# Repacking attention sums by DMA in place of TensorE transposes, with the output projection two slots later

## The chip, the cores and the metric

One NeuronCore of one Trainium2 chip runs the whole program in one launch. The metric is device time of one execution in microseconds (us). Inside it TensorE, VectorE, ScalarE and GpSimd work from separate instruction queues that meet at semaphores; SP and ScalarE start plain transfers, GpSimd the indirect ones.

## The reference

A gated transformer block over 16 sequences (batches) of 512 rows of 256 columns, 16 heads of 16, a context of 64 rows per batch, and a mixture of 16 experts behind it. What matters here is the attention's output:

```python
y = jnp.einsum('bhqk,bhkd->bhqd', jax.nn.softmax(att, axis=-1), v)          # causal, over the sequence
y = y + jnp.einsum('bhqk,bhkd->bhqd', jax.nn.softmax(attc, axis=-1), vc)    # over the context
y = y.transpose(0, 2, 1, 3).reshape(x.shape[0], T, C)
return y @ Wp + bp
...
x = x + jnp.tanh(g_xattn[0]) * attention(layernorm(x), ctx_512, ...)
x = x + jnp.tanh(g_ffn[0]) * ffn(layernorm(x), ...)      # router, top 2 of 16 experts, plus a shared part
```

## The kernel before

The attention is written as a software pipeline over batches: a body of code for each engine runs as "pro", "first", 14 times "mid", "last" and "post". In a mid body three batches are in work: the previous one gets its output projection, its layer norm and its routing; the current one its scores, exponentials and products with the values; the next one its projections.

A body has two halves, c = 0 and 1, of eight heads each, and in each half 24 slots (k). In a slot TensorE computes one unit of transposed scores into one of three banks of ScalarE (line 1366), ScalarE takes the exponential (line 869), GpSimd clears the masked part (line 700), and beside it TensorE computes "sm" units, ordinary scores of which VectorE takes row maxima (line 1199); those go through one ring of three PSUM banks with everything else that VectorE empties. Ahead of each half stand four projections (line 1355) with six sm units among them. The tables `PREV_UNITS`, `ROUTE_STEPS` and `CUR_UNITS` say at which (half, slot) which other unit is put; every engine runs its list in this order.

Products with the values (lines 1412 and 1429) give sums that are not yet divided, transposed: for a group g of four heads, partition 32 j + d is column d of head j, and partition 32 j + 16 the sum of the exponentials. There are two of them per group, "x" (context) and "s" (sequence), and ScalarE copies each to `usum` (line 835). Then, for each of eight units per batch:

- TensorE transposes the sums in four pieces into a bank (`transpose_sums`, line 1345), two units at the end of each half and at the start of the second, two at slots 6 and 11 of the second half, and two at the start of the next body, behind the transposes of the inputs;
- VectorE inverts the sums of the exponentials (line 1214) and multiplies (line 1216), into `yc` for x and `y` for s;
- GpSimd adds yc to y (`add_cross`, line 707).

In the next body, at slots 1 and 2 of the first half, TensorE transposes y back (`transpose_output`, line 1463), VectorE copies it to `yT` (line 1221), and at slots 4 to 7 four output projections follow (line 1472), whose results VectorE adds to the residual rows `xr` (line 1227).

GpSimd's queue at the turn of a body holds, in this order: the last masks, `split_max(0, 1)` (maxima split into bf16 parts, line 675), scatters of routed rows (line 659), add_cross, the residual's bias (line 729), more scatters, and `low_parts` (line 712), the last part of the next batch's projections. When that is done, SP writes the parts to memory (line 443) and fills the stack of the next batch's queries and keys pair by pair (lines 456 and 461), which TensorE reads from the sm units of the second half's projections on (line 1400). `max_rows` on SP (lines 469 and 471) sends the transposed maxima (line 1326) through memory. In "last", SP loads the experts' weights (`load_weights`, lines 1695 and 1697), and in "post" TensorE has work of the shared expert beside the routing (`shared_units`; its `hole_gate` at slot 8 is line 2229).

## Time and profile before

| | |
|---|---|
| time, median of 3 runs | 1621.92 us (1615.42 to 1626.18) |
| the profiled execution | 1628.67 us, its span 1626.9 us |
| TensorE busy, share of the span | 92% |
| VectorE, GpSimd, ScalarE | 73%, 55%, 53% |
| mean granted clock of TensorE | 0.978 of full |

The span is the part of the execution that the profiler's records cover. Busy shares are means over the attention (to about 1180 us), the experts, and the shared part with the sum of all.

### The profile page before, as it was taken

The numbers are of one execution on the slowest core, as the hardware profiler recorded it, in microseconds if no ns is written. First come the engines' busy times: TensorE is split into PE (matmuls) and PEld (weight loads), VectorE is DVE, ScalarE is ACT, GpSimd is POOL, SyncE is SP. The second block draws the span as 40 slices with busy tenths as digits, with TensorE's granted clock in tenths as the row PEclk, the third lists the DMA queues.
The fourth block names the chain that finished last, engine by engine and source line by source line (L and its number), as shares of the span: only waits on it lengthen the run. The fifth ranks groups of instructions, "written<-read, shape, count | busy, mean of one in ns | idle before, by whom it ended". The sixth has DMA issues, their size and how long they took to land.

```text
span 1626.9 us, 35849 instructions
## 1 busy us (share of the span) xinstructions
PE 1500.2 (92%) x11219; PEld 952.9 (59%) x11219; DVE 1186.6 (73%) x3093; ACT 855.1 (53%) x1823; POOL 889.8 (55%) x1529
## 2 busy tenths in 40 slices
PE   4899999999999999999999999999989888888796
PEld 2456555555655555565555556555447777777564
DVE  5777787877778787877878787788545555554797
ACT  3365665666556666656666565565603323232555
POOL 2244556464655646465564746556544555655663
PEclk8999999999999999999999999999989999999999
DMA  6754544554554454556445555545735664444797
GB/s 167 195 135 124 159 150 138 171 160 138 155 161 141 138 171 136 163 149 175 131 148 177 150 153 147 166 125 161 225 137 160 212 209 142 148 145 129 235 316 251
DMA packets 190613, 268.30 MB, mean 165 GB/s; under 512 B 33048, under 2 KB 136224, under 8 KB 190432
## 3 DMA queue, kind: packets, MB, share of 16 engines
q1 hardware_dynamic: 154208, 196.35, 42.4%
q0 software_dynamic: 12960, 36.51, 6.2%
q10 hardware_dynamic: 23264, 33.19, 6.1%
q8 instruction: 94, 1.54, 0.4%
q14 instruction: 87, 0.71, 0.2%
HBM read 160.28 MB, written 105.66 MB: 163 GB/s over the span
## 4 chain that ended last, share of the span: by engine, by line
PE 73%; DVE 11%; ACT 7%; issue 4%; POOL 3%; DMA 2%; SPq 1%; DVEq 1%; another core or an unknown queue 0%; POOLq 0%; ACTq 0%
PE scalar_bank L1355 10%; PE pv_self L1429 9%; PE vector_bank L1909 8%; PE scalar_bank L1366 8%; PE vector_bank L1403 6%; PE vector_bank L1345 4%; PE vector_bank L1314 4%; PE vector_bank L1400 4%; PE vector_bank L1472 3%; DVE nmax L1199 3%; PE pv_cross L1412 3%; PE pv_cross L1917 2%; PE vector_bank L1445 2%; PE scalar_bank L1896 2%; ACT q L808 2%
## 5 line engine op out<-in xcount | busy, mean ns | idle before, releaser
L1199 DVE TENSOR_REDUCE nmax<-vector_bank 128x1 f32<-128x384 f32 (+4 forms) x832 | 512.1, 641 | 88.8 <-PE vector_bank L1403 83.7
L869 ACT ACTIVATE pt<-scalar_bank 128x512 f32<-128x512 f32 x640 | 354.9, 600 | 221.3 <-PE scalar_bank L1366 216.9
L700 POOL TENSOR_SCALAR_AFFINE_SELECT pt<-pt 128x256 f32<-128x256 f32 (+1 forms) x640 | 229.7, 375 | 215.3 <-ACT pt L869 207.9
L1366 PE MATMUL scalar_bank<-stack 99*64 99x512 bf16 (+4 forms) x1280 | 282.3, 320 | 4.0 <-DMA stack<-max_scratch 2.0
L1403 PE MATMUL vector_bank<-stack 96*128 96x128 bf16 (+3 forms) x1024 | 243.9, 302 | 0.0
L1743 POOL DMA_INDIRECT rows<-pt x142 | 138.7, 977 | 124.1 <-DVE pt L1869 76.6
L1400 PE MATMUL vector_bank<-tri,ident_b 128*128 128x128 bf16 (+2 forms) x704 | 175.1, 249 | 14.6 <-DMA stack<-qk_scratch 10.6
L1355 PE MATMUL scalar_bank<-xnT,w_qk 128*128 128x512 f32 x384 | 185.9, 609 | 1.1 <-ACT xnT L794 1.1
L1429 PE MATMUL pv_self<-pt,vst 128*32 128x512 f32 (+3 forms) x2048 | 161.0, 438 | 0.1
L659 POOL DMA_INDIRECT rows<-xn,slot x128 | 132.1, 1032 | 52.8 <-issue 28.4
L1400 PEld LDWEIGHTS vector_bank<-tri,ident_b 128*128 128x128 bf16 x704 | 67.5, 97 | 152.0 <-DVE nmax L1199 79.9
L1909 PE MATMUL vector_bank<-pt 128*128 128x128 f32 x1136 | 150.9, 276 | 1.1 <-DVE pt L1840 1.1
L712 POOL TENSOR_TENSOR parts<-q,parts 128x1600 bf16<-128x1600 f32 x30 | 96.9, 3232 | 94.9 <-ACT parts L824 94.6
L1909 PEld LDWEIGHTS vector_bank<-pt 128*128 128x128 f32 x1136 | 139.0, 193 | 1.4 <-ACT pt L1757 1.3
L1366 PEld LDWEIGHTS scalar_bank<-stack 99*128 99x128 bf16 (+1 forms) x1280 | 102.6, 101 | 61.5 <-ACT pt L869 19.6
L808 ACT ACTIVATE q<-scalar_bank,bias 128x512 f32<-128x512 f32 (+1 forms) x128 | 75.4, 589 | 108.8 <-PE scalar_bank L1355 104.3
L1403 PEld LDWEIGHTS vector_bank<-stack 96*128 96x128 bf16 x1024 | 95.8, 99 | 50.9 <-issue 25.4
L1757 ACT ACTIVATE pt<-scalar_bank 128x256 f32<-128x256 f32 x142 | 54.8, 386 | 103.8 <-PE scalar_bank L1896 99.2
L1429 PEld LDWEIGHTS pv_self<-pt,vst 128*32 128x32 f32 x2048 | 52.4, 109 | 83.0 <-issue 61.3
L1355 PEld LDWEIGHTS scalar_bank<-xnT,w_qk 128*128 128x128 f32 x384 | 69.3, 196 | 52.5 <-issue 50.6
L1862 DVE TENSOR_TENSOR pt<-pt,vector_bank 128x128 f32<-128x128 f32 x142 | 40.3, 284 | 78.7 <-ACT pt L1764 71.5
L1137 DVE TENSOR_TENSOR q<-q,parts 128x512 f32<-128x512 f32 (+1 forms) x128 | 77.9, 609 | 20.9 <-ACT parts L817 16.7
(304 smaller groups left out, 2698.7 us busy)
## 6 DMA issues: line engine op xcount, KB each, us to landing
qk_scratch<-parts SPq DMA_DIRECT2D x31, 1200.0 KB, 4.8
stack<-qk_scratch SPq DMA_DIRECT2D x120, 192.0 KB, 3.0
pt<-rows SPq DMA_DIRECT2D x142, 132.0 KB
stack<-qk_scratch SPq DMA_DIRECT2D x248, 72.0 KB, 2.6
pt<-rows SPq DMA_DIRECT2D x16, 1024.0 KB, 6.3
stack<-qk_scratch SPq DMA_DIRECT2D x124, 128.0 KB, 3.1
stack<-qk_scratch SPq DMA_DIRECT2D x240, 36.0 KB, 2.2
xt<-in_x_dram ACTq DMA_DIRECT2D x15, 512.0 KB, 5.2
```

The lines of the kernel that those rows point to most:

```text
L659: pool.indirect_dma_start(out=rows[:, :], out_offset=bass.IndirectOffsetOnAxis(ap=slot[:, i:i + 1], axis=0), in_=src[:, i % QT, :], in_off ...
L700: pool.affine_select(out=v, in_=v, compare_op=ALU.is_ge, fill=0.0, base=0, pattern=pat, channel_multiplier=-1).then_inc(masked, 1)
L808: act.activation(q32[:, cols], bank(kind, ("proj", c, i))[:, 0:cols.stop - cols.start], ACT.Identity, bias=bias[:, 2 * i + c:2 * i + c + 1 ...
L869: act.activation(dst, bank(kind, ("st", c, k))[:, :], ACT.Exp, scale=SCALE).then_inc(scalar_drained, 1)
L1199: dve.tensor_reduce(dst, src, axis=AX, op=ALU.max, negate=True).then_inc(vector_drained, 1)
L1355: last = pe.matmul(ps[:, :], wq[("q", "cq", "k")[i]][:, k, c, :], xnT[:, k, :], start=(k == 0), stop=(k == KC - 1))
L1366: return pe.matmul(out, stack[c][0:rows, head, key0:key0 + nk], stack[c][0:rows, head, q0:q0 + nq], start=True, stop=True, **kw)
L1400: pe.matmul(ps[:, 0:n * w].rearrange("p (h t) -> p h t", t=w)[:, :, qt * P:w], ident_b[:, :], tri[:, 0:n, :], start=True, stop=False, skip ...
L1403: last = pe.matmul(ps[:, i * w:(i + 1) * w], stack[c][0:STACK, h0 + i, qt * P:(qt + 1) * P], stack[c][0:STACK, h0 + i, K0:K0 + w], start=F ...
L1429: last = pe.matmul(pv_self[32 * j:32 * j + 32, kt * P:T], vst[:, kt, c, HEAD_GROUP * g + j, :], src, start=(kt == KT_ORDER[0]), stop=(kt = ...
L1743: pool.indirect_dma_start(out=self.rows[:, :], out_offset=bass.IndirectOffsetOnAxis(ap=self.xg[r][:, self.C:self.C + 1].bitcast(U32), axis=0),
L1909: last = pe.matmul(psGU[q][:, m * P:(m + 1) * P], self.staged[q][:, c, m, :], self.xT[q][:, c, :], start=(c == 0), stop=(c == KC - 1))
```

## The change

The transposes of the sums and of y go, with the VectorE and GpSimd work behind them. In their place:

- ScalarE, behind the copies of a group, starts two transfers (`store_sums`): the four rows of sums of exponentials of x and s go from SBUF to 64 of the 128 partitions of `sums[c]`, 64 columns each, and the whole 512 KB of usum goes to memory (`sum_scratch`).
- VectorE inverts the 128 x 64 sums of a half (`invert_sums`), for the first half at slot 13 of the second half, for the second half behind the first projection of the next body.
- SP writes the inverses to memory (`write_inverse`, 32 KB), reads the sums of 8 heads back without the unused rows, x beside s, to `packed` with partition 8 d + head (`read_packed`, 512 KB), and reads the inverses back, each row to 16 partitions (`read_inverse`, 512 KB).
- One engine multiplies packed by the inverses and adds x and s into `yT`: GpSimd for the first half behind its last masks of the body (`first_half_outputs`), VectorE for the second half at slot 3 of the next body's first half (`second_half_outputs`).
- The output projections move from slots 4 to 7 to slots 6 to 9, and the routing steps behind them by two slots (the last ones, rl and rk, by one). The rows of Wp are loaded in the order of the packed partitions, in two transfers.

```diff
-PREV_UNITS = {(0, 1): ("yT", 0), (0, 2): ("yT", 1), (0, 4): ("wp", 0), (0, 5): ("wp", 1), (0, 6): ("wp", 2), (0, 7): ("wp", 3),
-              (0, 17): ("rT", 0), (0, 18): ("rT", 1), (0, 19): ("rT", 2), (0, 20): ("rT", 3), (0, 22): ("rl",), (1, 12): ("rk",)}
+PREV_UNITS = {(0, 6): ("wp", 0), (0, 7): ("wp", 1), (0, 8): ("wp", 2), (0, 9): ("wp", 3),
+              (0, 19): ("rT", 0), (0, 20): ("rT", 1), (0, 21): ("rT", 2), (0, 22): ("rT", 3), (0, 23): ("rl",), (1, 13): ("rk",)}
...
+SUMS_INVERTED = (1, 13)
+SUMS_SCALED = (0, 3)
...
-CUR_UNITS = {(1, 6): ("tU", 0, 1, "x"), (1, 11): ("tU", 0, 1, "s"),
-             (0, 2): ("mT", 0, 1), (0, 16): ("mT", 1, 0), (1, 2): ("mT", 1, 1)}
+CUR_UNITS = {(0, 2): ("mT", 0, 1), (0, 16): ("mT", 1, 0), (1, 2): ("mT", 1, 1)}
...
+            def read_packed(s, c):
+                n = normalised(s, c)
+                for g in range(2):
+                    sp.wait_ge(sums_stored[c][g], 16 * (s + 1))
+                if n > 1:
+                    sp.wait_ge(y_added, YADD.credit + n - 1)
+                rows = uscr[c].rearrange("g (j r) w t -> g j r (w t)", r=32)[:, :, 0:D, :]
+                sp.dma_start(packed[:, :, :].rearrange("p w t -> p (w t)"),
+                             rows.rearrange("g j d x -> d (g j) x")).then_inc(packed_in, 16)
+            def write_inverse(s, c):
+                n = normalised(s, c)
+                sp.wait_ge(sums_inverted, n)
+                if n > 2:
+                    sp.wait_ge(inverse_in, 16 * (n - 2))
+                sp.dma_start(iscr[c].rearrange("h w (k i) -> (h w k) i", i=SUM_RUN), sums[c][:, :]).then_inc(inverse_stored, 16)
+            def read_inverse(s, c):
+                n = normalised(s, c)
+                sp.wait_ge(inverse_stored, 16 * n)
+                if n > 1:
+                    sp.wait_ge(scaled, n - 1)
+                rows = iscr[c].rearrange("h w t -> h (w t)").unsqueeze(0).to_broadcast([D, HU, 2 * T])
+                sp.dma_start(inverse[:, :, :].rearrange("p w t -> p (w t)"), rows).then_inc(inverse_in, 16)
...
             def body(kind, b):
                 prev, cur, nxt = PARTS[kind]
+                if prev:
+                    write_inverse(b - 1, 1)
+                    read_packed(b - 1, 1)
+                    read_inverse(b - 1, 1)
                 if cur:
                     max_rows(kind, b, 0, 1)
...
                     experts.load_weights(sp, 1)
                 if nxt:
                     write_parts(kind, b, 1)
+                if cur and not nxt:
+                    write_inverse(b, 0)
+                    read_packed(b, 0)
+                    read_inverse(b, 0)
...
                     for pair in range(HU // 2):
                         if pair == 2:
+                            if cur:
+                                read_inverse(b, 0)
                             max_rows(kind, b, 0, 0)
                         read_stack(kind, b, 1, pair)
+                        if pair == 0 and cur:
+                            write_inverse(b, 0)
+                            read_packed(b, 0)
...
-            def add_cross(kind, b, c, g):
...
+            def first_half_outputs(kind, b):
+                n = normalised(b, 0)
+                pool.wait_ge(packed_in, 16 * n)
+                pool.wait_ge(inverse_in, 16 * n)
+                pool.sem_inc(passed, 1)
+                pool.tensor_tensor(packed[:, :, :], packed[:, :, :], inverse[:, :, :], ALU.mult).then_inc(scaled, 1)
+                if PARTS[kind][0]:
+                    pool.wait_ge(vector_filled, VU.upto(kind, b, ("wp", QT - 1)))
+                pool.wait_ge(scaled, n)
+                pool.sem_inc(passed, 1)
+                pool.tensor_tensor(yT[:, 0, :], packed[:, 0, :], packed[:, 1, :], ALU.add).then_inc(y_added, 1)
...
                     mask_group(kind, b, 1, 1)
+                    first_half_outputs(kind, b)
...
+            def store_sums(kind, b, c, g):
+                act.wait_ge(pv_drained, PV.upto(kind, b, ("s", c, g)))
+                if b > 0:
+                    act.wait_ge(inverse_stored, 16 * normalised(b - 1, c))
+                act.dma_start(sums[c][64 * g:64 * g + 64, :], usum_all[D:P:32, 2 * g:2 * g + 2, :].rearrange("j w t -> j (w t)")
+                              ).then_inc(sums_in[c], 16)
+                if b > 0:
+                    act.wait_ge(packed_in, 16 * normalised(b - 1, c))
+                act.dma_start(uscr[c, g], usum_all[:, 2 * g:2 * g + 2, :]).then_inc(sums_stored[c][g], 16)
...
+                        if c == 1 and k == 0:
+                            store_sums(kind, b, 0, 0)
...
+                        if c == 1 and k == 9:
+                            store_sums(kind, b, 0, 1)
...
                             unnormalised(kind, b, "x", 1, 1)
+                            store_sums(kind, b, 1, 0)
                             unnormalised(kind, b, "s", 1, 1)
+                            store_sums(kind, b, 1, 1)
...
+            def invert_sums(s, c):
+                dve.wait_ge(sums_in[c], 32 * (s + 1))
+                dve.reciprocal(sums[c][:, :], sums[c][:, :]).then_inc(sums_inverted, 1)
+            def second_half_outputs(s):
+                n = normalised(s, 1)
+                dve.wait_ge(packed_in, 16 * n)
+                dve.wait_ge(inverse_in, 16 * n)
+                dve.tensor_tensor(packed[:, :, :], packed[:, :, :], inverse[:, :, :], ALU.mult).then_inc(scaled, 1)
+                dve.wait_ge(scaled, n)
+                dve.tensor_tensor(yT[:, 1, :], packed[:, 0, :], packed[:, 1, :], ALU.add).then_inc(y_added, 1)
...
             def output_projection(kind, b, t):
                 if t == 0:
-                    pe.wait_ge(vector_drained, VU.upto(kind, b, ("yT", KC - 1)))
+                    pe.wait_ge(y_added, YADD.upto(kind, b, 1))
```

## Rows read from the trace of the kernel before

**Rows 1.** The page: busy time of each engine, and the chain by engine.
```profile
PE 1500.2 (92%) x11219; PEld 952.9 (59%) x11219; DVE 1186.6 (73%) x3093; ACT 855.1 (53%) x1823; POOL 889.8 (55%) x1529
...
PE 73%; DVE 11%; ACT 7%; issue 4%; POOL 3%; DMA 2%; SPq 1%; DVEq 1%; another core or an unknown queue 0%; POOLq 0%; ACTq 0%
```

**Rows 2.** Windows of one batch: us busy of PE, PEld, DVE, ACT, POOL; clock, DMA share, GB/s.
```profile
697.00:768.00 71.00, 69.27 (x568) 40.63 (x567) 56.96 (x156) 43.93 (x88) 41.58 (x81) 1.00 0.56 157
707.00:730.00 23.00, 22.24 (x189) 13.77 (x188) 20.37 (x50) 14.22 (x29) 14.22 (x28) 1.00 0.53 146
```

**Rows 3.** The chain that ended last, its shares by line, cut by the view.
```profile
by line: PE scalar_bank L1355 10.1%; PE pv_self L1429 8.6%; PE vector_bank L1909 8.2%; PE scalar_bank L1366 7.6%; PE vector_bank L1403 5.6%; issue 4.0%; PE vector_bank L1345 3.9%; PE vector_bank L1314 3.6%; PE vector_bank L1400 3.5%; PE vec
```

**Rows 4.** Timeline of TensorE in one batch: start, us, then what [idle before].
```profile
697.53 1.04 PE L1345 MATMUL vector_bank<-ident,usum 128*128 128x128 f32 x8
698.40 1.92 PE L1355 MATMUL scalar_bank<-xnT,w_qk 128*128 128x512 f32 x4
...
708.26 0.66 PE L1463 MATMUL vector_bank<-ident,y 128*128 128x128 f32 x4 [0.62 <-DVE nmax L1199]
...
722.14 0.22 PE L1326 MATMUL vector_bank<-ident_b,mparts 128*96 128x128 bf16 x1
...
732.30 0.38 PE L1400 MATMUL vector_bank<-tri,ident_b 128*128 128x512 bf16 x1
```

**Rows 5.** Timeline of ScalarE with its queue's transfers, the same batch.
```profile
698.20 1.18 ACTq L848 DMA_DIRECT2D ctile<-in_ctx_dram  x2
```

**Rows 6.** Timeline of GpSimd, the same batch.
```profile
688.71 2.08 POOL L700 TENSOR_SCALAR_AFFINE_SELECT pt<-pt 128x128 f32<-128x128 f32 x5
691.86 0.24 POOL L675 CAST mparts<-nmax 128x32 bf16<-128x32 f32 x1 [1.07 <-DVE nmax L1199]
...
699.79 0.72 POOL L707 TENSOR_TENSOR y<-y,yc 128x256 f32<-128x256 f32 x1 [1.35 <-DVE y L1216]
...
709.35 3.23 POOL L712 TENSOR_TENSOR parts<-q,parts 128x1600 bf16<-128x1600 f32 x1
...
720.71 0.30 POOL L682 TENSOR_TENSOR mparts<-mres,mparts 128x32 bf16<-128x32 f32 x1
```

**Rows 7.** Timeline of VectorE, the same batch.
```profile
717.78 0.37 DVE L1032 BATCH_NORM_AGGREGATE mv<-stats 128x2 f32<-128x6 f32 x4
```

**Rows 8.** Instructions of one tile and of line 1214: ns least/median/most, shapes.
```profile
L2184 DVE TENSOR_TENSOR yT<-yT,pt x2: 1215/1220/1226, 1525.9 to 1527.2; 128x1024 f32<-128x1024 f32 x2
...
L1214 DVE RECIPROCAL recip_s<-vector_bank x64: 247/258/259, 90.6 to 1176.8; 128x16 f32<-128x16 f32 x64
```

**Rows 9.** Timeline of SP's queue: stack transfers of three fills.
```profile
686.42 1.83 SPq L461 DMA_DIRECT2D stack<-qk_scratch  x4
...
724.82 1.83 SPq L461 DMA_DIRECT2D stack<-qk_scratch  x4
...
755.75 1.82 SPq L461 DMA_DIRECT2D stack<-qk_scratch  x4
```

**Rows 10.** Waits of SP's queue: us in total, times, longest.
```profile
SPq L471 <- DMA max_scratch<-mT: 128.5, 63, 5.4
```

**Rows 11.** DMA issues: queue, count, KB each, median us to landing.
```profile
xt<-in_x_dram ACTq DMA_DIRECT2D x15, 512.0 KB, 5.2
...
x<-xr ACTq DMA_DIRECT2D x15, 512.0 KB, 3.7
```

**Rows 12.** Timeline of TensorE behind the last batch.
```profile
1180.41 3.69 PE L1472 MATMUL vector_bank<-w_p,yT 128*128 128x256 f32 x16 [0.99 <-issue]
1183.94 5.30 PE L2229 MATMUL pv_self<-xt,parts 128*128 128x512 f32 x12
1192.75 0.84 PE L1440 MATMUL vector_bank<-ident,xn 128*128 128x128 f32 x6 [3.51 <-DVE xn L1040]
```

**Rows 13.** The window table, behind the last batch (columns as in rows 2).
```profile
1196.00:1204.00 8.00, 8.00 (x20) 4.89 (x20) 3.60 (x26) 1.20 (x2) 1.03 (x3) 0.51 0.23 87
```

**Rows 14.** Timeline of SP's queue: the last expert weights of the second part.
```profile
1173.33 1.21 SPq L1697 DMA_DIRECT2D stack<-L_ffn_expert_down_w_dram  x1
```

135 lines of the change are left out of this document (42 added, 93 removed).

## Prediction

> **What bounds the kernel now.** I read the page first, then the busy table of one inner batch, then the chain that ended last, and only then the engines' own timelines around the places that the change touches. The page says that TensorE is busy for 92% of the span and carries 73% of the chain [rows 1]. The reader should see that no other engine comes near that share. The table of one batch (71 us long) says the same of the stretch that is changed: TensorE 69.3 of 71 us at the full granted clock, VectorE 57.0, ScalarE 43.9, GpSimd 41.6 [rows 2]. So a microsecond taken from TensorE is worth up to a microsecond, if nothing else then comes last. VectorE is the next in line and not evenly loaded: through the slots of the first half it is busy for 20.4 of 23 us, 89%, against 80% over the batch [rows 2].
>
> **What is removed, per batch.** Eight units of four transposes of the sums (line 1345) hold 3.9% of the chain [rows 3]; 0.039 x 1626.9 / 16 batches = 4.0 us. Two units of four transposes of y (line 1463) are 0.66 us each, 1.3 us [rows 4]. One of them waited 0.62 us for VectorE to empty a bank, a wait that goes with it [rows 4]. Together 5.9 us. VectorE loses eight reciprocals of 0.26 [rows 8], eight products and two copies. GpSimd loses four additions of 0.72 us, one of them with a wait of 1.35 us ahead of it [rows 6].
>
> **What is added.** ScalarE issues eight transfers per batch. Two in a row take 1.18 us of its queue [rows 5], beside which an activation already begun goes on. Three of the four pairs lie where ScalarE waits for scores or products anyway; the pair at slot 0 of the second half stands in a row of activations, and I charge 0.2 us per batch (bounds 0 and 1.2).
> VectorE gets two reciprocals of 64 columns. 16 columns take 0.26 us [rows 8]; 64 take between 0.26 (all of it fixed) and 1.04 (all in proportion), and I take 0.6. It also gets one product of 1024 columns, 1.22 us [rows 8], and one sum of 512, half of it, 0.6. The product and sum stand at slot 3 of the first half, the sum waiting for the product: 1.85 us in a stretch where VectorE has little room.
> GpSimd gets the same two for the first half. Its 1600 columns take 3.23 us [rows 6], so 1024 take 2.07 and 512 take 1.03, 3.1 us together, at the end of the batch.
> Transfers: 2 MB of stores, 1 MB of packed reads, 1 MB of inverses per batch. A batch moves 157 GB/s x 71 us = 11.1 MB now at a share of 0.56 [rows 2], so in proportion the share rises to about 0.79 of a batch of 68 us: not a bound by itself, but the reason why I take the upper part of what rows show for a transfer's landing.
>
> **What of the removed time stays covered by something else.**
> First, the batch boundary. The eight transposes at 697.53 filled the time in which ScalarE copied the last turned inputs that the projections at 698.40 wait for [rows 4]. The inputs' own transposes end just after 697.6, so without the filler the projections still start about 0.5 us later than the removed 0.87 would say: loss 0.5.
> Second, slot 6 of the first half, where the first output projection now waits for VectorE's sum. Its chain begins with the last sums: store to 128 rows about 2 us (a small round trip through memory is on average 128.5 / 63 = 2.04 us [rows 10]), inversion behind the first projection's subtraction, about 702.5 in the old clock, store again 2.0, then the 512 KB read of 3.7 to 5.2 us [rows 11]: 708.2 to 709.7. VectorE arrives at slot 3 at about 708. So it waits 0 to 1.7 us, then works 1.85, and the projection can start at about 710.5, where TensorE would have been ready at about 709.3. Loss 1.2 (bounds 0 and 2.5).
> On this chain I weigh one rule. The Trainium skill's page DMA: Bandwidth & Descriptors, section "Anatomy of one DMA", gives each transfer a fixed cost of about 2.0 us plus its bytes over 436 GB/s. That agrees with the 2.04 us round trip of [rows 10]; for the 512 KB read it gives an estimate of 3.2 us where the rows show 3.7 to 5.2. By the rule the inverse would land at 707.7, and the loss would be about 0.6.
> Third, the routing steps move two slots later with the projection. The statistics' aggregate stood at 717.78 [rows 7]; GpSimd's rstd, and behind it in the same queue split_max(1, 0), ended at 721.01, 1.1 us ahead of the transposition at 722.14 that needs it [rows 4, 6]. Two slots are about 1.8 us. Loss 0.6 (bounds 0 and 1.5).
> Fourth, GpSimd at the boundary. The last mask ended at 690.79 (call it M), and low_parts then came 18.6 us later with the queue nearly full: it started at 709.35 and ended at 712.58 [rows 6]. From there the scratch write and fourteen stack transfers end their issue at 726.65 [rows 9], landing some 2 us later (a 2.04 us round trip [rows 10]), and TensorE's first maxima of the next half need them at 732.30, M + 41.5 [rows 4]. Now the product and sum (3.1 us, and 0.2 between) stand ahead of all this; they wait for the inverse of the first half, which SP reads behind the second pair of stack transfers, ending at 688.25 in this batch and at 757.57 in the next [rows 9]. With 0.8 us for the two new issues in front and 3.7 to 5.2 us to land, the wait w after M is 0.3 to 3.5 us; I take 2. The old steps without their additions and that wait take 17.5 - 1.4 - 1.4 = 14.7 us. So low_parts ends at M + w + 21.2, and the stack is in at M + w + 21.2 + 14.1 + 2.2 = M + w + 37.5, with w = 2 at 39.5. TensorE, without what is removed in that stretch, would be there at about 38.8. Loss 0.7 (bounds 0 and 2.5).
> The sum is 5.9 - 0.5 - 1.2 - 0.6 - 0.7 - 0.2 = 2.7 us per batch, and over 15 batch periods 40 us. None of these terms can be a gain: each adds a wait or lets one stay. The edits in the weights' load and the changed buffers cost nothing that I can find: they lie in the prologue behind other loads.
>
> **The end of the attention.** After the last batch nothing covers the chain. SP is issuing expert weights until 1174.54 [rows 14], and only then may write_inverse, read_packed and read_inverse of the first half go; 2.0 and 5.2 us later GpSimd does 3.1 us: 1184.9. There is one packed buffer, so the second half's read waits for that sum: 5.2 + 1.85 us, 1192.4 on the old clock. The old projections ran at 1180.41, 3.69 us for four [rows 12]. Three of them now come before the shared gate (slot 8 holds it), the fourth at slot 9 behind its 5.30 us [rows 12]: 1192.4 + 2.8 + 5.3 + 0.9 = 1201.4. Statistics, rstd and normalise are some 4 us, so the transposes that stood at 1192.75 [rows 12] stand at about 1205.5: 13 us late, and the routing, the scatters and the experts hang on them. TensorE's clock was 0.51 of full after a wait of 3.51 us here [rows 12, 13]; a longer wait may bring half speed (1.2 GHz) into the gate, another 5 us. Cost 14 (bounds 6 and 20).
>
> The profiled execution took 1628.67 us (1626.9 of span and 1.8 around it): 1628.67 - 40 + 14 = 1602.7. It stands 6.75 us over the median of 1621.92, so the forecast in the median is **1595 us**.
>
> **Rivals.**
> A. TensorE gets all of it: of the losses only 0.7 us is real, so 5.2 us per batch, 78, less 15 at the end, from the median 1622: 1559. For it: TensorE's 92%. Against: the four places above, each with a row.
> B. VectorE takes it. The inverse lands after 709.7, VectorE stands still at slot 3, and the maxima behind it come late through the whole of the first half, where it has no gaps to recover in. Then 2 of the 2.7 us go, 0.7 to 1.0 stays: 14 less 14, 1622, no change. For it: VectorE's 57 of 71 us with the gaps elsewhere [rows 2].
> C. Slower, by one mechanism: GpSimd's wait w for the first inverse at the end of the batch. Everything behind it in GpSimd's queue (split_max, scatters, xr, low_parts) moves with it, and the stack arrives one for one later. Up to w = 1.3 TensorE doesn't notice; at w = 3.8 the batches give only what the end costs (0.9 per batch), and beyond that each us costs 15. At w = 5.5: 40 - 15 x 3.5 is -12, plus 14, 26 us slower: 1648. For it: SP's in-order queue puts seven stack transfers ahead of that read. Against: the old rows bring w to 3.5 at most [rows 9, 11].
>
> **Chances.** The forecast's own case, 1575 to 1612, 0.5; A 0.18; B 0.2; C 0.12. The range runs from A to just past B: 1555 to 1625, leaving out C and the lower edge of A. One per cent (16 us) is about what separates a change from none here. Faster by over 1% (under 1606): A and nine tenths of the forecast's case, 0.62. Within: the rest of it and B, 0.26. Slower: C, 0.12.
>
> **What would show it.** Right: no lines 1345 and 1463 in the chain; a batch of about 68.3 us; TensorE waiting shortly at the first output projection and at the transposition of the maxima at slot 16; GpSimd waiting for a DMA behind its last mask, about 2 us; TensorE idle for over 10 us behind the last batch, and the expert stage starting some 14 us later after that batch's last products. Wrong: a batch under 66.5 us (then A), VectorE waiting on the inverse for more than 2 us (B), or TensorE waiting for the stack at the first maxima of each half (C).

## The result and the profile after

The change makes the kernel slower: 1846.9 us median (10 runs, 1837.7 to 1858.7) against 1621.5 before (10 runs), a ratio of 1.138 with the interval 1.135 to 1.142. The forecast was 1595 us.

The page of the changed kernel, busy times and the chain by engine (for [rows 1]):

```profile
PE 1502.5 (82%) x10579; PEld 918.3 (50%) x10579; DVE 1144.5 (62%) x2869; ACT 853.0 (46%) x1823; POOL 904.5 (49%) x1497
...
PE 47%; DMA 17%; DVE 14%; SPq 8%; issue 7%; ACT 4%; DVEq 0%; POOL 0%; another core or an unknown queue 0%; ACTq 0%; POOLq 0%
```

TensorE is busy for as long as before (1502.5 against 1500.2 us) although 640 of its matmuls are gone, and its share of the span falls from 92 to 82%. The chain that was 73% TensorE's is now 47% TensorE's; DMA went from 2 to 17%, SyncE's queue (SPq) from 1 to 8%.

Thirteen inner batches, from the inputs' first transpose of one to that of the last, in the window table (columns as in [rows 2]); first the kernel before:

```profile
124.60:1051.20 926.60, 903.88 (x7373) 529.76 (x7372) 739.73 (x2002) 570.89 (x1118) 532.62 (x1032) 1.00 0.52 152
```

and the changed kernel, the thirteen and one of them:

```profile
123.00:1221.40 1098.40, 910.38 (x6853) 504.76 (x6853) 704.79 (x1820) 568.55 (x1118) 544.15 (x1004) 0.91 0.62 179
...
798.80:883.10 84.30, 69.57 (x530) 38.00 (x529) 54.65 (x140) 43.85 (x86) 42.41 (x78) 0.92 0.66 187
```

A batch takes 1098.4 / 13 = 84.5 us instead of 926.6 / 13 = 71.3: 171.8 of the 216.6 us that separate the two spans (1843.5 and 1626.9). Another 32.2 lie between there and the last product of the last batch, 14.1 behind it, and -1.6 ahead. TensorE is busy for 70.0 us of a batch (69.5 before, with the transposes), at a granted clock of 0.91 instead of 1.00.

Where TensorE stands still, from the table of waits over the same thirteen batches (us, times, longest):

```profile
PE vector_bank L1510 <- DVE yT L1280: 103.0, 13, 11.2
PE vector_bank L1487 <- DVE nmax L1264: 16.3, 26, 0.9
PE scalar_bank L1413 <- DMA stack<-max_scratch: 13.7, 11, 2.7
PE vector_bank L1492 <- DVE xT L1113: 13.2, 13, 1.0
PE scalar_bank L1402 <- ACT xnT L842: 8.3, 13, 0.6
PE vector_bank L1381 <- issue: 8.1, 14, 0.9
```

Line 1510 is the first output projection: 103.0 / 13 = 7.9 us per batch. Lines 1487 and 1492 are the routing's transposes and logits, 2.3 us together. The 0.6 us at line 1402 (projections behind the turned inputs) is the boundary loss that was forecast as 0.5.

One boundary in the timelines. SyncE's queue (line 502 reads the inverses, 493 stores them, 484 reads the packed sums, 471 and 473 move the maxima's rows, 463 is part of the stack transfers):

```profile
876.93 1.83 SPq L463 DMA_DIRECT2D stack<-qk_scratch  x4
878.86 0.56 SPq L502 DMA_DIRECT2D inverse<-inverse_scratch  x1
879.47 0.73 SPq L471 DMA_DIRECT2D max_scratch<-mT  x1
886.63 0.77 SPq L473 DMA_DIRECT2D stack<-max_scratch  x1
...
892.12 2.03 SPq L463 DMA_DIRECT2D stack<-qk_scratch  x4
894.27 0.36 SPq L493 DMA_DIRECT2D inverse_scratch<-sums  x1
894.74 0.55 SPq L484 DMA_DIRECT2D packed<-sum_scratch  x1
896.35 0.51 SPq L502 DMA_DIRECT2D inverse<-inverse_scratch  x1
```

GpSimd, VectorE and TensorE at the same boundary:

```profile
876.62 2.08 POOL L744 TENSOR_SCALAR_AFFINE_SELECT pt<-pt 128x128 f32<-128x128 f32 x5
885.79 2.35 POOL L753 TENSOR_TENSOR packed<-packed,inverse 128x1024 f32<-128x1024 f32 x1 [7.09 <-DMA inverse<-inverse_scratch]
888.31 1.26 POOL L758 TENSOR_TENSOR yT<-packed 128x512 f32<-128x512 f32 x1 [0.17 <-DVE nmax L1264]
...
905.87 3.22 POOL L763 TENSOR_TENSOR parts<-q,parts 128x1600 bf16<-128x1600 f32 x1
```

```profile
890.04 0.54 DVE L1272 RECIPROCAL sums<-sums 128x64 f32<-128x64 f32 x1
...
902.49 1.22 DVE L1278 TENSOR_TENSOR packed<-packed,inverse 128x1024 f32<-128x1024 f32 x1 [6.18 <-DMA inverse<-inverse_scratch]
903.75 0.69 DVE L1280 TENSOR_TENSOR yT<-packed 128x512 f32<-128x512 f32 x1
```

```profile
904.49 2.08 PE L1510 MATMUL vector_bank<-w_p,yT 128*128 128x256 f32 x4 [6.90 <-DVE yT L1280]
```

The last mask ends at 878.70; SyncE issues the read of the first half's inverses at 878.86, and GpSimd can use it at 885.79. The small write of the maxima, issued next in the same queue, is waited for from 880.2 to 886.6. Only then come two pairs of stack transfers (14 transfers; their last four are the row at 892.12), and only behind these the second half's inverses, which VectorE had ready at 890.58: written at 894.27, read at 896.35, used at 902.49. TensorE's projection starts at 904.49. GpSimd, whose product waited 7.09 us, reaches the low parts at 905.87, 27.2 us after the last mask; before it was 18.6 [rows 6].

The clock around that wait (window table, PEclk is the third number from the end):

```profile
896.00:905.00 9.00, 2.00 (x10) 1.03 (x9) 2.78 (x5) 2.33 (x5) 5.40 (x9) 0.63 0.67 152
905.00:912.00 7.00, 7.00 (x44) 5.07 (x43) 4.23 (x11) 2.04 (x4) 6.50 (x10) 0.75 0.40 152
912.00:921.00 9.00, 7.64 (x59) 3.28 (x56) 6.98 (x20) 5.65 (x11) 4.87 (x13) 1.00 0.81 235
```

It falls to 0.63 in the stretch of the wait, is 0.75 in the next 7 us, in which the projections run, and then full again.

Behind the last batch (for [rows 12]):

```profile
1374.99 2.36 PE L1476 MATMUL pv_self<-pt,vst 128*32 128x512 f32 x32 [0.56 <-ACT usum L883]
...
1399.83 4.63 PE L1510 MATMUL vector_bank<-w_p,yT 128*128 128x256 f32 x12 [20.68 <-issue]
1404.30 5.30 PE L2254 MATMUL pv_self<-xt,parts 128*128 128x512 f32 x12
1409.44 1.03 PE L1510 MATMUL vector_bank<-w_p,yT 128*128 128x256 f32 x4
1415.72 1.94 PE L1487 MATMUL vector_bank<-ident,xn 128*128 128x128 f32 x8 [5.25 <-DVE xn L1105]
```

The structure is the forecast one: three projections, the shared gate, the fourth. The last product ends at 1377.35, the routing's transposes start 38.4 us later; before it was 17.9 (1174.88 and 1192.75).

### The profile page after: what moved, and what is told of

Its sections match the earlier page's. It is cut to its first block, busy times and chain, and to the rows that moved or that the text cites. A ratio compares the mean times of both kernels' runs of the same rounds, so it can differ in the third digit from the quotient of the medians.

```text
span 1843.5 us, 34529 instructions
## 1 busy us (share of the span) xinstructions
PE 1502.5 (82%) x10579; PEld 918.3 (50%) x10579; DVE 1144.5 (62%) x2869; ACT 853.0 (46%) x1823; POOL 904.5 (49%) x1497
## 4 chain that ended last, share of the span: by engine, by line
PE 47%; DMA 17%; DVE 14%; SPq 8%; issue 7%; ACT 4%; DVEq 0%; POOL 0%; another core or an unknown queue 0%; ACTq 0%; POOLq 0%
DMA max_scratch<-mT 7%; PE vector_bank L1934 7%; PE scalar_bank L1402 7%; PE vector_bank L1510 5%; PE pv_self L1476 5%; PE scalar_bank L1413 5%; DMA inverse<-inverse_scratch 5%; SPq L463 4%; DVE nmax L1264 4%; PE vector_bank L1450 3%; SPq L458 2%; PE vector_bank L1447 2%; DMA stack<-max_scratch 2%; PE vector_bank L1492 2%; PE scalar_bank L1921 2%
## 5 line engine op out<-in xcount | busy, mean ns | idle before, releaser
L1413 PE MATMUL scalar_bank<-stack 99*64 99x512 bf16 (+4 forms) x1280 | 292.7, 330 | 36.2 <-DMA stack<-max_scratch 22.1
L1450 PE MATMUL vector_bank<-stack 96*128 96x128 bf16 (+3 forms) x1024 | 249.2, 309 | 0.0
L1510 PE MATMUL vector_bank<-w_p,yT 128*128 128x256 f32 x256 | 99.5, 530 | 142.2 <-DVE yT L1280 121.5
L1402 PE MATMUL scalar_bank<-xnT,w_qk 128*128 128x512 f32 x384 | 200.6, 650 | 10.1 <-ACT xnT L842 10.1
L1447 PE MATMUL vector_bank<-tri,ident_b 128*128 128x128 bf16 (+2 forms) x704 | 179.6, 255 | 17.2 <-DMA stack<-qk_scratch 10.7
L1413 PEld LDWEIGHTS scalar_bank<-stack 99*128 99x128 bf16 (+1 forms) x1280 | 104.7, 103 | 116.0 <-DMA stack<-max_scratch 27.2
L1510 PEld LDWEIGHTS vector_bank<-w_p,yT 128*128 128x128 f32 x256 | 64.0, 268 | 161.9 <-DVE yT L1280 127.1
L753 POOL TENSOR_TENSOR packed<-packed,inverse 128x1024 f32<-128x1024 f32 x16 | 38.0, 2377 | 125.9 <-DMA inverse<-inverse_scratch 97.0
```

Of the source, the lines that this page charges most:

```text
L1402: last = pe.matmul(ps[:, :], wq[("q", "cq", "k")[i]][:, k, c, :], xnT[:, k, :], start=(k == 0), stop=(k == KC - 1))
L1413: return pe.matmul(out, stack[c][0:rows, head, key0:key0 + nk], stack[c][0:rows, head, q0:q0 + nq], start=True, stop=True, **kw)
L1447: pe.matmul(ps[:, 0:n * w].rearrange("p (h t) -> p h t", t=w)[:, :, qt * P:w], ident_b[:, :], tri[:, 0:n, :], start=True, stop=False, skip ...
L1450: last = pe.matmul(ps[:, i * w:(i + 1) * w], stack[c][0:STACK, h0 + i, qt * P:(qt + 1) * P], stack[c][0:STACK, h0 + i, K0:K0 + w], start=F ...
L1510: last = pe.matmul(ps[:, 0:C], yT[:, k, t * P:(t + 1) * P], wp[:, k, :], start=(k == 0), stop=(k == KC - 1))
```

## Experiments

The ratio of a kernel compares its times with runs of the kernel before on the same chip, where the median of the kernel before was between 1620.6 and 1626.8 us. "Batch" is the mean of thirteen inner batches of the profiled run, "wait" TensorE's wait at the first output projection, summed over them and divided by 13.

| kernel | median us | ratio to before, 95% | batch us | wait us |
|---|---|---|---|---|
| before | 1621.5 | | 71.3 | |
| the change | 1846.9 | 1.138 (1.135 to 1.142) | 84.5 | 7.9 |
| order | 1864.9 | 1.149 (1.145 to 1.153) | 85.7 | 6.0 |
| small | 1816.0 | 1.120 (1.116 to 1.124) | 81.9 | 5.3 |
| traffic | 1632.4 | 1.008 (1.005 to 1.011) | 71.4 | |
| later4 | 1721.8 | 1.061 (1.057 to 1.065) | 77.1 | 5.0 |
| poolq | 1817.8 | 1.117 (1.111 to 1.122) | 82.4 | 5.7 |
| filler | 1845.1 | 1.134 (1.130 to 1.139) | 84.7 | 2.3 |
| rstd | 1847.4 | 1.137 (1.133 to 1.141) | 84.2 | 7.5 |
| poolq_later2 | 1756.7 | 1.080 (1.076 to 1.084) | 78.5 | 3.7 |
| nowait | 1790.1 | 1.102 (1.094 to 1.110) | 80.4 | 2.0 |
| later6 | 1741.1 | 1.073 (1.070 to 1.077) | 77.5 | 0 |
| poolq_later6 | 1773.9 | 1.094 (1.090 to 1.098) | 80.2 | 0.1 |
| nowait0 | 1819.7 | 1.119 (1.115 to 1.123) | 83.4 | 6.6 |
| nowait01 | 1712.0 | 1.055 (1.052 to 1.058) | 76.1 | 0.8 |
| dve_first | 1830.1 | 1.126 (1.122 to 1.130) | 83.2 | 6.8 |
| dve_first_later4 | 1732.2 | 1.066 (1.060 to 1.071) | 77.2 | 4.5 |
| nowait01_old | 1638.5 | 1.008 (1.004 to 1.011) | 72.0 | 1.5 |
| nowait01_nodve | 1698.8 | 1.043 (1.037 to 1.049) | 75.7 | 0.2 |
| old | 1793.8 | 1.100 (1.095 to 1.105) | 81.4 | 9.5 |

### First round: order, size, traffic, four slots

The theories are numbered as the expectations name them. The first (1) was that SyncE only comes late to the second half's inverses; its rival (2) that 4 MB more per batch slow everything. Expectations stand as they were written before each run.

**order**
```diff
                         if pair == 2:
-                            if cur:
-                                read_inverse(b, 0)
                             max_rows(kind, b, 0, 0)
+                            if cur:
+                                read_inverse(b, 0)
```


> One part moved: the read of the first half's inverses is issued behind the two small transfers of the maxima instead of ahead of them; the same bytes. Theory 1 (the second half's inverses are late because SyncE comes to them late: it stands for 7 us in front of the maxima's write, which is queued behind the 512 KB read): that wait falls from 7 to about 2 us, the second half's inverses are sent 4 to 5 us earlier, TensorE's wait at the first output projection falls from 8 to 3 or 4 us, and 15 batches give 60 to 75 us: 1772 to 1787 us. Theory 2 (4 MB more per batch fill the DMA engines, whatever the order): the wait moves to other transfers, 1830 to 1850 us.

Measured 1864.9: slower. The wait at the projection fell by 1.9 us, not by 4 to 5, and GpSimd's wait for the first half's inverse grew (from 97.0 to 126.5 us in the whole table of waits), which holds the one packed buffer and so the second half's read. What the order gives at one end it takes at the other.

**small**
```diff
-... .to_broadcast([D, HU, 2 * T])
-sp.dma_start(inverse[:, :, :]...
+... .to_broadcast([2, HU, 2 * T])
+sp.dma_start(inverse[0:16, :, :]...
```


> Leaves out part of the normalisation: of the 128 rows of inverses only 16 are read (64 KB for 512 KB, twice a batch), the others stay at one. The order is as in the changed kernel. Theory 1: the write behind the first read waits 2 us instead of 7, and the second read lands in 2.5 us instead of 6, so TensorE's wait of 8 us at the first output projection goes nearly altogether: 1847 - 15 x 8 = about 1725 us, less with the clock that comes back (1690). Theory 2: 0.9 of the 4 MB that were added go, about a quarter of the 225 us: 1790 us.

Measured 1816.0, a gain of 31 where theory 1 wanted 122 or more. Read and product in one boundary, SyncE's queue and VectorE in one timeline:

```profile
711.85 0.65 SPq L502 DMA_DIRECT2D inverse<-inverse_scratch  x1
...
716.77 1.22 DVE L1279 TENSOR_TENSOR packed<-packed,inverse 128x1024 f32<-128x1024 f32 x1 [6.39 <-DMA inverse<-inverse_scratch]
```

64 KB, issued by 712.5, are used at 716.77: 4.3 us, where the row above had 512 KB in 5.6 (896.86 to 902.49). That an eighth of the bytes took three quarters of the time doesn't show that bytes don't matter, as the edit also changed how the read is divided. In the trace of the change, where the leading count is `D` = 16, a read reports its end in 16 landings; in small, where it is 2, in 2 landings (in the boundary shown at 716.06 and 716.67) behind one report about 0.5 us after the issue. Shared out evenly, a landing stands for 32 KB in both kernels. Theory 1's sum fails all the same; why the smaller read took so long stays open.

**traffic**
```diff
+    read_inverse(b - 1, 1); ...; read_packed(b - 1, 1)   # body's start, SyncE
+    read_packed(b, 0); ...; read_inverse(b, 0)           # among the second half's stack pairs
+    store_copies(b, c, g)                                # ScalarE's queue, where store_sums stands
```


> The kernel before, with transposes and all, and beside it the large transfers of the change with nothing that waits for their data: per batch four stores of 512 KB and four reads of 512 KB (two of them eight rows of 4 KB for 128 partitions) at the same places of the same queues, from and to a tile that nothing else uses; the eight small transfers are left out. Theory 1: only the maxima's small transfers behind the reads come later, 2 us of a batch at most: 1622 to 1655 us. Theory 2: most of the loss is there without any wait for the data: 1750 us or more.

```profile
125.70:1053.40 927.70, 902.75 (x7373) 528.70 (x7371) 738.95 (x2002) 570.86 (x1118) 526.58 (x1032) 1.00 0.73 210
```

1632.4 us, 0.8% over before: 71.4 us per batch at a full clock, with the DMA engines' share up from 0.52 to 0.73. Theory 2 falls. The large transfers alone cost some 12 us; the rest comes from what waits for them, or from another part of the change.

**later4**
```diff
-... (0, 6): ("wp", 0), ... SUMS_SCALED = (0, 3)
+... (0, 10): ("wp", 0), ... SUMS_SCALED = (0, 7)   # all routing steps +4 slots
 def mask_group(kind, b, c, g):
+    if k == 5 and (c, g) == (0, 1) and PARTS[kind][0]: route_rstd(b)   # was ahead of split_max(1, 0)
```


> VectorE's product and sum of the second half, the output projection, and all the routing steps behind them stand four slots later (product at slot 7, projections at 10 to 13), rstd of the routing behind split_max(1, 0); transfers as in the changed kernel. Theory 1: four slots are 3.6 us, which come off a wait of 8 us per batch: 1847 - 15 x 3.6 = 1793 us, some 5 us less since the shared gate then stands ahead of the projections at the end. Theory 2: what is late by traffic is late at the stack as well, and the scores take the wait over: 1830 us or more.

1721.8: 125 us, more than twice what the slots account for, although 5.0 of the 7.9 us of wait are still there. So something else than this wait had gone with the slots. Theory 1 couldn't explain it.

### Second round: queue, clock, rstd

**poolq**
```diff
-    sp.dma_start(packed..., inverse..., iscr...)
+    pool.dma_start(...)   # first half at masks 4 and 8 of the last group,
+                          # second half behind split_max(0, 1)
```


> The two stores and four large reads of the inverses and packed sums are issued by GpSimd on its own queue instead of by SyncE: those of the first half between the masks of the last group, those of the second half behind split_max(0, 1) with two scatters between store and read. Slots as in the changed kernel. Theory 4 (SyncE's one queue works in order: the inverses stand behind fourteen stack transfers and a 512 KB read, and the small run that follows them stands behind the inverses, so even 64 KB took 5 us): inverted at 7.6 us after the inputs' first transpose as before, stored at about 10.5, read at about 15, sum at 17, so 2 us of TensorE's 7.9 us wait at the first output projection are left, and most of the clock's loss goes too: a batch of 73 to 75 us, 1680 to 1710 us. Theory 5 (three landings and a VectorE product are simply longer than the slots in between, on any queue): 4 to 6 us of wait remain, 1770 to 1810 us.

1817.8; 5.7 us of wait stayed, inside theory 5's 4 to 6, with a time just over its range. One boundary, GpSimd and VectorE:

```profile
877.10 0.61 POOL L741 DMA_DIRECT2D inverse_scratch<-sums  x1 [1.91 <-DVE sums L1269]
...
882.92 0.57 POOL L750 DMA_DIRECT2D inverse<-inverse_scratch  x1 [1.22 <-DMA inverse_scratch<-sums]
...
887.53 1.23 DVE L1275 TENSOR_TENSOR packed<-packed,inverse 128x1024 f32<-128x1024 f32 x1 [4.48 <-DMA inverse<-inverse_scratch]
```

The 32 KB store, issued by 877.71, let the read go at 882.92: 5.2 us on a queue with no stack transfers in it; GpSimd's row names it as what it waited for. The DMA share was 0.87 from 876 to 888 us. In the boundary of the change shown above, the read could go 1.7 us after the same store's issue (894.63 to 896.35). Over the thirteen batches the second half's store begins 3.8 us after the inversion on SyncE's queue and 0.3 on GpSimd's, but the read follows its issue after 2.7 us there and 4.6 here: half of what the new queue saves is lost again at once. In all it gave 29 of 225 us. That agrees with the Trainium skill, page DMA: Bandwidth & Descriptors, section "Issuing engines are not separate DMA queues": all three engines' transfers run on the same 16 DMA engines and interleave, and starting them elsewhere saves only the time to issue.

**filler**
```diff
 ps = claim_v(kind, b, ("wp", t))
+if t == 0 and PARTS[kind][1]:
+    for _ in range(14):
+        pe.matmul(ps[:, 0:C], ident[:, :], wv[:, 0, :], start=True, stop=True)
```


> Fourteen products of 128x256 without use (into the bank of the first output projection, 0.46 us each, 6.4 us) stand ahead of TensorE's wait of 7.9 us there, in the inner batches; the rest as in the changed kernel. They fit into the wait. Theory 3 (the granted clock of 0.91 that follows the wait costs 6 us of a batch beside the wait itself: TensorE's busy time is 70.0 us though 5.9 us of work are gone): the clock stays near full and 4 to 6 us per batch come back, 1755 to 1785 us. Rival (the wait is of the transfers' making and takes up what TensorE gains): 1840 to 1850 us.

```profile
122.40:1223.40 1101.00, 979.30 (x7166) 571.96 (x7216) 701.53 (x1820) 568.82 (x1118) 542.75 (x1004) 0.95 0.63 180
```

1845.1: the clock rose from 0.91 to 0.95 over the batches and nothing came back. The first projection behind the wait took 1.45 us instead of 2.07 in the mean of the thirteen batches, but it began 0.6 us later; at slot 21 the exponentials stood 0.5 us earlier in a batch than in the change, and at the next half's first slot no earlier. Theory 3 falls in the form in which it stood.

**rstd**
```diff
-    if prev: route_rstd(b)
     ...
     split_max(kind, b, 1, 0)
+    if prev: route_rstd(b)
```


> One part of the last of the earlier experiments alone: GpSimd's rstd of the routing stands behind split_max(1, 0) instead of ahead of it; slots as in the changed kernel. If its wait for the late statistics holds up the maxima of the next half, TensorE's wait of 1.1 us for the maxima's rows and some of ScalarE's and GpSimd's go: 1 to 2 us per batch, 1815 to 1832 us. If the 71 us of that experiment that four slots (54 us) don't account for came from this part alone: 1775 us.

1847.4: nothing. What later4 gained came from its slots.

**poolq_later2**: both edits, as above, with two slots.

> The inverses' transfers on GpSimd's queue, and all steps from the product of the second half on two slots later than in the changed kernel, with rstd behind split_max(1, 0) (in the second group's masks). Theory 4: the last 2 us of the wait are covered by 1.8 us of slots, the clock is full again, a batch takes 66 to 70 us, and the end costs less since nothing waits behind the weights: 1570 to 1640 us. Theory 5: 2 to 4 us of wait remain with a lowered clock, 1720 to 1770 us.

1756.7, inside theory 5's range: 3.7 us of wait left, and two slots again gave more (61 us against poolq) than the 2.0 us per batch by which the wait fell.

### Third round: without the wait, and later still

**nowait**
```diff
-write_inverse(b - 1, 1); read_packed(b - 1, 1); read_inverse(b - 1, 1)
 def second_half_outputs(s):
-    dve.wait_ge(packed_in, 16 * n); dve.wait_ge(inverse_in, 16 * n)
+    dve.wait_ge(y_added, YADD.credit + n - 1)
```


> Leaves out part of the normalisation: the second half's packed sums and inverses are neither read nor its inverses stored; VectorE multiplies and adds what the first half left in the same tiles, at the same slot with the same instructions. The first half and all stores of sums are as in the changed kernel, and 1 of the 4 MB per batch goes. Theory 5 (what costs is that three landings in a row, in the stretch where the DMA engines are fullest, end about 8 us after TensorE reaches the first output projection; all else is what follows from that wait): no wait there, the clock at full, a batch of 66 to 70 us, 1560 to 1625 us. Rival (the routing steps, the maxima's rows or GpSimd's product hold the batch up by themselves): a batch of 75 us or more, 1690 us or more.

1790.1, on the rival's side. Theory 5, on which I would have settled, falls as a sole cause: with that wait down to 2 us, three quarters of the loss stay.

**later6** and **poolq_later6**: as later4 with six slots, the second with the edit of poolq; rstd at the eighth mask.

> As the kernel with everything four slots later, now six (product at slot 9, projections at 12 to 15, the last routing step in the last slot of the second half); transfers on SyncE's queue. With four slots the sum was ready 22 us after the inputs' first transpose and TensorE was there at 17. Theory 5: two slots take some 2 us more from the 5 us that were left, a batch of 74 to 75 us, 1680 to 1700 us. If the wait only moves with the slots: 1720 us.

> Six slots later and the inverses' transfers on GpSimd's queue, where the second half's sum was ready at 20.2 us instead of 22.6. Theory 5: TensorE reaches slot 12 at 19 us, so about 1 us of wait is left and the clock stays near full: a batch of 68 to 72 us, 1590 to 1650 us. Rival (what was moved comes late at the other end: routing steps in the last slots, rows for the scatters): a wait elsewhere, 1680 us or more.

1741.1 and 1773.9. TensorE doesn't wait at the projection any more, and both are slower than later4. Scores now wait 3.0 us per batch for the maxima's rows in later6, 2.1 in poolq_later6, where products also wait 1.5 us for GpSimd's masks; another 1.8 and 3.0 us at the sm units have no releaser in the profile. Both missed theory 5's numbers; that a wait moves with the slots came nearest (1720).

### Fourth round: the first half's wait on GpSimd

**nowait0**
```diff
-write_inverse(b, 0); read_packed(b, 0); read_inverse(b, 0)
 def first_half_outputs(kind, b):
-    pool.wait_ge(packed_in, 16 * n); pool.wait_ge(inverse_in, 16 * n)
+    pool.wait_ge(y_added, YADD.credit + n - 1)
```


> Leaves out part of the normalisation: the first half's packed sums and inverses are neither read nor its inverses stored; GpSimd multiplies and adds what the second half left in the same tiles, with the same instructions at the end of the batch, without a wait for a transfer. The second half is as in the changed kernel. Theory 6 (two waits cost, and the first is GpSimd's 7.9 us for the first half's inverse behind its last mask: split_max, the scatters, the low parts and the first masks of the next batch stand behind it in its queue, and the low parts begin 10 us later than before): the low parts begin at about 17 us instead of 23, the second half's inverses come 4 us earlier too, a batch of 74 to 77 us, 1690 to 1745 us. Theory 5 alone (only the output projection's wait counts): 80 us, 1780 us.

**nowait01**: both edits.

> Leaves out the whole normalisation: neither half's packed sums or inverses are read, no inverse is stored; both products and sums are made of a tile of ones, with the same instructions in the same places. The stores of the sums, the reciprocals and the later slots stay. Theory 6: with neither wait nothing is late, the clock is full, and a batch takes what was forecast for it or a little less, 66 to 69 us: 1540 to 1600 us. Rival (a third cause: ScalarE's stores, the later routing steps, VectorE's added work): 73 us or more, 1650 us or more.

1819.7 is above what either theory had; 1712.0, with 76.1 us per batch, is on the rival's side. Without the first wait 27 us come back, without the second 57, without both 135: the two overlap, and each covers for the other when it is taken away alone. With the waits go the reads that they are for and SyncE's issues; the large transfers by themselves were worth 12 us in traffic. But 1712 is at least 112 us over what was expected of a kernel without waits, so a third part was open.

**dve_first**, **dve_first_later4**
```diff
-    pool.tensor_tensor(packed..., inverse..., ALU.mult)   # GpSimd, behind the last mask
+    if prev and (c, i) == (0, 1): first_half_outputs(b - 1)   # VectorE, next batch
```


> The first half's product and sum are made by VectorE behind the second subtraction of the next batch instead of by GpSimd behind its last mask; all data is used as in the changed kernel. Theory 6: GpSimd has nothing to wait for, its low parts begin at about 13 us instead of 23 and the masks behind them too; the second half's wait of 8 us stays, VectorE's 1.9 us lie in a busier place: a batch of 79 to 81 us, 1770 to 1800 us. Theory 5 alone: no gain, 1845 us or more.

> VectorE makes the first half's product and sum, and all from the second half's product on is four slots later. Theory 6: GpSimd's wait gone, 3 to 4 us of TensorE's wait at the output projection left: a batch of 71 to 74 us, 1640 to 1690 us. If the wait for the second half alone decides: as with four slots later alone, 1722 us.

1830.1 and 1732.2. GpSimd's low parts come at 14 us after the inputs' first transpose instead of 23, and TensorE still waits 6.8 us at the projection: 17 us gained where theory 6 wanted 47 or more, and none with four slots. GpSimd's lateness is real, but under the second wait it hardly shows.

### Fifth round: the two slots

**nowait01_old**, **nowait01_nodve**, **old**
```diff
 # nowait01_old and old: tables of the kernel before
-(0, 6): ("wp", 0), ... (0, 19): ("rT", 0), ... (0, 23): ("rl",), ...  SUMS_SCALED = (0, 3)
+(0, 4): ("wp", 0), ... (0, 17): ("rT", 0), ... (0, 22): ("rl",), ...  SUMS_SCALED = (0, 1)
 # nowait01_nodve
-packed[:, :, :], packed[:, :, :], inverse[:, :, :]
+packed[:, :, 0:1], packed[:, :, 0:1], inverse[:, :, 0:1]
```


> As the kernel without either wait (whole normalisation left out, constants multiplied and added by the same instructions), but every slot as in the kernel before: projections at 4 to 7, routing transposes at 17 to 20, logits at 22; VectorE's product and sum at slot 1, three slots ahead of the projection as in the change. Theory 7 (third cause: two slots later puts the routing's transposes and logits at the last slots of the first half, where TensorE waits 2.4 us for VectorE, the granted clock falls to 0.61 and 3.6 us are lost up to the next half's first scores): 76 us per batch become 70 to 72, 1620 to 1655 us. Theory 8 (third cause: VectorE's 1.9 us of product and sum in its fullest stretch): 75 us or more, 1695 us or more.

> As the kernel without either wait, slots as in the change, and the products and sums of VectorE and GpSimd cut to one column each (the rest of y is a constant). Theory 7: nearly as with them, 1690 to 1715 us. Theory 8: VectorE's 1.9 us come back with the waits behind them, 73 us or less per batch, 1640 to 1670 us.

> The change with all its transfers and data, but without the move by two slots: projections at 4 to 7, all routing steps where they were before, VectorE's product and sum at slot 1. Theory 7: TensorE's wait at the first projection grows by two slots, 1.9 us, and 3 to 4 us at the end of the first half come back: 1800 to 1830 us. Theory 8 or neither: the wait grows and nothing comes back, 1865 to 1880 us.

1638.5, 1698.8 and 1793.8: theory 7 in all three (the last 6 us under its range). The move by two slots costs 73 us without the waits (1712.0 to 1638.5) and 53 with them (1846.9 to 1793.8); VectorE's added work is worth 13 (the edit cut only VectorE's product and sum; GpSimd's stayed whole, which its expectation had otherwise). The end of the first half, TensorE in nowait01, slots as in the change:

```profile
842.26 0.44 PE L1476 MATMUL vector_bank<-ident,xn 128*128 128x128 f32 x2 [0.36 <-DVE nmax L1250]
...
843.93 3.04 PE L1481 MATMUL vector_bank<-router_w,xT 128*128 128x16 f32 x16 [1.02 <-DVE xT L1099]
846.81 3.76 PE L1391 MATMUL scalar_bank<-xnT,w_qk 128*128 128x512 f32 x4
```

and its clock:

```profile
842.00:846.00 4.00, 2.72 (x17) 2.46 (x17) 2.12 (x6) 1.38 (x3) 2.15 (x7) 0.82 0.65 160
846.00:850.00 4.00, 4.00 (x9) 2.12 (x10) 0.22 (x1) 0.00 (x0) 1.63 (x2) 0.50 0.77 221
850.00:854.00 4.00, 4.00 (x19) 2.23 (x18) 2.02 (x4) 1.78 (x3) 0.00 (x0) 0.83 0.00 0
```

The same place in nowait01_old:

```profile
805.25 1.93 PE L1480 MATMUL vector_bank<-router_w,xT 128*128 128x16 f32 x16
...
807.25 1.88 PE L1390 MATMUL scalar_bank<-xnT,w_qk 128*128 128x512 f32 x4
```

```profile
804.00:808.00 4.00, 3.99 (x42) 3.21 (x41) 3.55 (x9) 1.64 (x4) 0.79 (x3) 1.00 0.53 135
```

In nowait01 the last routing transpose and the logits come behind the last scores: TensorE stands 1.02 us with nothing else to issue, its clock is 0.50 in the next four us, the logits take 3.04 us instead of 1.93 and the next projection 3.76 instead of 1.88. Two slots earlier the same work lies between scores, and no row has a wait.

## Why the prediction was wrong

Time from the inputs' first transpose to ScalarE's exponential of a slot (half, slot), us, means of thirteen batches, shows where the batch grows:

| slot | before | change | nowait01 | nowait01_old | old | later4 |
|---|---|---|---|---|---|---|
| 0, 6 | 16.5 | 14.8 | 14.6 | 18.6 | 27.8 | 14.7 |
| 0, 9 | 19.4 | 28.7 | 19.5 | 21.8 | 31.2 | 16.3 |
| 0, 21 | 30.7 | 41.8 | 32.5 | 33.1 | 42.4 | 36.8 |
| 1, 0 | 43.5 | 57.5 | 49.0 | 44.9 | 54.4 | 48.3 |
| 1, 12 | 55.6 | 69.6 | 61.1 | 57.0 | 66.4 | 62.4 |
| end | 71.3 | 84.5 | 76.1 | 72.0 | 81.4 | 77.1 |

Two steps show: 11.1 us up to slot 21 in the change and 2.9 us more between slot 21 and the next half's first (15.7 against 12.8). old lacks the second step (11.9), nowait01 nearly all of the first. later4 lacks the second step too (11.5); its logits stand at slot 3 of the second half, behind scores of that half. Against the change that is 4.2 us per batch, by estimate 63 of the 125 us that later4 gained and theory 1 couldn't explain. In poolq the step takes 15.8 us, in poolq_later2, with the logits at slot 1 of the second half, 12.4. So what counts is less how late the logits come than whether they stand at the very end of a half.

- **What bounds the kernel** ("a microsecond taken from TensorE is worth up to a microsecond"): nothing of it came back. With the transposes gone, no wait for data and the old slots, a batch takes 72.0 us, 0.7 more than before. TensorE's busy time fell by 2.7 us (69.5 to 66.8) where 4.0 + 1.3 were forecast; the granted clock was 0.97 instead of 1.00, which by estimate takes 2.0 of the 66.8 us. Its waits grew from 1.7 to 5.2 us. Three of the longest in that kernel stand below: at the projection (now at slot 4), for the maxima's rows, and for the turned inputs. The first, with line 1498's smaller row 1.5 us per batch, is VectorE's: in the rows under the table TensorE waits until VectorE is through with the product and the sum and has copied mT. So this kernel prices the removal together with VectorE's added work, and what the removal alone is worth is not shown. Which of the waits a better placement would close was not tried.

```profile
PE vector_bank L1498 <- DVE mT L1253: 15.4, 10, 4.1
PE scalar_bank L1401 <- DMA stack<-max_scratch: 12.3, 9, 2.7
...
PE scalar_bank L1390 <- ACT xnT L827: 8.3, 13, 0.6
```

```profile
854.81 1.22 DVE L1266 TENSOR_TENSOR packed<-packed,inverse 128x1024 f32<-128x1024 f32 x1
856.06 0.69 DVE L1268 TENSOR_TENSOR yT<-packed 128x512 f32<-128x512 f32 x1
...
857.02 1.10 PE L1498 MATMUL vector_bank<-w_p,yT 128*128 128x256 f32 x4 [1.25 <-DVE mT L1253]
```

- **"Second, slot 6"**, the step that failed most: forecast 1.2 us, at most 2.5, measured 7.9. I had the inverses ready at 702.5 - 696.3 = 6.2 us after the batch's start (the first row of the inputs' transposes) and SyncE free to write them at once, 2.0 for the store and 3.7 to 5.2 for the read. Measured in the boundary shown (start 883.1): ready at 7.5, issued at 11.2, because SyncE was still in the stack transfers behind the maxima's write behind the first half's read; read issued at 13.3, landed at 19.4. The inverses were ready 1.3 us late, SyncE issued their store 3.7 us after that, and the read took 6.1 us from its issue, 0.9 to 2.4 more than the rows of before had; only the store's 2.1 us were as forecast. What the term left out is SyncE's order: it took the queue to be free. The estimate of 3.2 us for the read by the Trainium skill (page DMA: Bandwidth & Descriptors, section "Anatomy of one DMA", whose fit is of transfers that GpSimd issues, while SyncE issued these) is further off than the rows of before were: measured were 5.6 us from the end of the issue here.
- **"Third, the routing steps"**: forecast 0.6 us, bound 1.5, for the one wait I looked at, the maxima's transposes at slot 16. That wait is there: TensorE stands 0.55 us at line 1381 in slot 16 of every one of the thirteen batches, where the kernel before had no wait (the profile names no releaser). The larger loss was elsewhere, at the end of the half, where the prediction had no term: 3.1 us per batch with the waits (84.5 to 81.4), 4.1 without (76.1 to 72.0). The last routing transpose and the logits had come behind the last scores.
- **"Fourth, GpSimd"**: w was taken as 2 us, bound 3.5; measured 7.1, because SyncE came to the read at M + 0.2 and its data was there 6.4 us after the end of the issue. C's mechanism is in the trace: the low parts end 30.4 us after M, where M + w + 21.2 gives 28.3. By the prediction's own price w = 7.1 gives 1622 - (40 - 15 x 5.1) + 14 = 1672 us, so C alone names the sign and not the size. It counts fully only once the second wait is gone: 27 us alone, 78 on top of nowait. The sum of the prediction added the losses up as if each stood alone; these two overlap.
- Right: the boundary loss (0.6 for 0.5), and the prices of ScalarE's issues and VectorE's instructions (0.55 + 0.47 us for a pair of issues, for 1.18; 1.22 + 0.69 us for product and sum, for 1.85).
- Right by luck: the end of the attention. From the last product to the end of the program the change takes 14.1 us more, for a forecast of 14. But the routing's transposes are 20.5 us late for a forecast of 13, and the first transposes of the experts (lines 1896 and 1921) come 20.9 us later for a forecast of 14; some 7 us come back behind them, which no term of the prediction had.

In the medians: the waits 135 us with the change's slots and 155 with the old ones (old less nowait01_old), the slots 73 and 53, together 208, and some 12 us (1638.5 against 1626.8 on the same chip) remain, where a gain of 26 (40 less 14 at the end) was forecast. The first two parts are shown by leaving them out; what the 12 us consist of is not. How the two waits divide is not settled, as they overlap. No version with all its data kept beat the kernel before; the nearest is later4 at 1721.8.

## What to carry to other kernels

Before a unit is replaced by a chain of transfers, write down for every hop which engine issues it and what stands ahead of it in that queue in the profile after the change, and read the landing from the busiest stretch, not from an average. Transposes that fill an engine between other units may hide waits that show when they go, so a removed microsecond needs the next wait named too. When units move to later slots, look at what each then stands behind: here two slots put the logits behind the last scores, and two slots more took them out again. And when one suspected wait gives back little, take both away together before calling either innocent.

## What the runs showed of the hardware

A transfer's landing was told by its size only in part. From the end of the issue, 512 KB took 5.6 and 6.4 us on SyncE's queue in the boundary shown, 64 KB in two landings took 4.3 in small, and a 32 KB store took at most 1.7 on SyncE's queue and 5.2 on GpSimd's. The large transfers with nobody waiting cost 0.8% of the time, though they raised the DMA engines' share from 0.52 to 0.73. In the boundary shown, TensorE's granted clock was 0.50 (1.2 GHz) from 899.0 us, within a wait of 6.9 us, to 908.5, and the first projections took 2.08 and 1.90 us against 1.11 for the later ones; keeping the clock up with empty products gave nothing. At the end of the first half in nowait01, behind 4 us in which TensorE was busy for 2.72, the clock was at 0.50 too, and a projection took 3.76 us for 1.88.
